# Counting the router's marks group by group on TensorE, without GpSimd's additions

## The edit

GpSimd's `add_marks` and its last addition go. TensorE counts the marks of groups 0 to 5 and `same_before` ahead of the second layer of expert 3, and groups 6 and 7 where it counted everything before, ahead of expert 5 (`HELD` is 5). `same_before` is made by GpSimd as it was.

```diff
-SUMMED = 5
+COUNTED = 6
...
-            def add_marks(g):
-
-                pool.wait_ge(cmp_done, g + 1)
-                need(pool, sum_done, g - 1)
-                PT(cmp[:, 0, :, :], cmp[:, 0, :, :], cmp[:, g, :, :], ALU.add).then_inc(sum_done, 1)
-
...
-            add_marks(1)
-            add_marks(2)
 
             pool.wait_ge(same_done, 1)
             PT(same_before[:, :, :], same[:, :, :], tri.unsqueeze(1).to_broadcast([P, E, P]), ALU.mult).then_inc(before_done, 1)
-            for g in range(3, SUMMED):
-                add_marks(g)
-            pool.wait_ge(before_done, 1)
-            pool.wait_ge(sum_done, SUMMED - 1)
-            PT(cmp[:, 0, :, :], cmp[:, 0, :, :], same_before[:, :, :], ALU.add).then_inc(sum_done, 1)
...
             for e in range(3, E):
+                if e == 3:
+
+                    pe.wait_ge(gsub_done, 4)
+                    pe.wait_ge(cmp_done, COUNTED)
+                    for g in range(COUNTED):
+                        count(cmp[:, g, :, :], first=(g == 0))
+                    pe.wait_ge(before_done, 1)
+                    count(same_before)
                 if e == HELD:
-
-                    pe.wait_ge(gsub_done, 4)
-                    pe.wait_ge(sum_done, SUMMED)
-                    count(cmp[:, 0, :, :], first=True)
-                    for g in range(SUMMED, G - 1):
+                    for g in range(COUNTED, G - 1):
                         pe.wait_ge(cmp_done, g + 1)
                         count(cmp[:, g, :, :])
                     pe.wait_ge(cmp_done, G)
```

More of the change, by code:

```diff
@@ L281, in build @@
             "gate_step gsub_done gexp_done prob_done padj_done")
-        own_mm, own_copied, cmp_done, sum_done, same_done, before_done, count_mm, wgt_done = sems(
-            "own_mm own_copied cmp_done sum_done same_done before_done count_mm wgt_done")
+        own_mm, own_copied, cmp_done, same_done, before_done, count_mm, wgt_done = sems(
+            "own_mm own_copied cmp_done same_done before_done count_mm wgt_done")
         stat2, vpe2_done, rstd2_done, xnm_done, g_mm, gT_done = sems("stat2 vpe2_done rstd2_done xnm_done g_mm gT_done")
```

## What the kernel has to compute

```python
gate = jax.nn.softmax(tok @ Wgate.T, axis=-1)
k_cap = bs // E                                # 1024 // 8 = 128
vals, idx = jax.lax.top_k(gate.T, k_cap)
w = vals.T
...                                            # experts on the chosen tokens: fc1, gelu, fc2
y = y * w[..., None]
tok = tok.at[idx_flat].add(y.reshape(-1, d))
```

## Where the time went without the edit

| | |
|---|---|
| time, median of 2 runs | 166.62 us (166.53 to 166.72) |
| profiled execution: time | 165.82 us |
| profiled execution: span of the slowest core | 164.0 us |
| PE (TensorE) busy | 139.7 us (85%), 1904 matmuls |
| DVE (VectorE) busy | 124.2 us (76%), 265 instructions |
| ACT (ScalarE) busy | 111.0 us (68%), 248 instructions |
| POOL (GpSimd) busy | 45.1 us (28%), 64 instructions |
| chain that ended last | PE 42%, DVE 27%, issue 13%, ACT 9%, DMA 5% |

### One profiled run, no edit

One profiled execution on the slowest core, in us unless ns is written; L12 is line 12 of the kernel. 1 busy time (PEld: TensorE's weight loads), 2 busy tenths in 40 slices (PEclk: granted clock), 3 DMA queues, 4 the chain that ended last, 5 costly groups with the idle time before them and its releaser, 6 DMA issues.

```text
span 164.0 us, 4806 instructions; the slowest of 8 cores (158.8 to 164.0 us)
## 1 busy us (share of the span) xinstructions
PE 139.7 (85%) x1904; PEld 97.8 (60%) x1904; DVE 124.2 (76%) x265; ACT 111.0 (68%) x248; POOL 45.1 (28%) x64
## 2 busy tenths in 40 slices
PE   7389999998499999887899887890799799999982
PEld 5233758764446647447467385870799757666742
DVE  0488769969338898999989989899889953333484
ACT  3113787977177989599799775991659848778370
POOL 1227903020007033059040101665559011110000
PEclk9955799999659999999999999998589999999999
DMA  3899998899800000000000000000000000000000
GB/s 105 110 342 278 328 299 295 241 363 360 288 28 0 4 0 4 0 4 10 0 4 0 4 0 4 4 0 0 4 0 0 8 0 0 0 4 0 0 4 16
DMA packets 3054, 12.75 MB, mean 78 GB/s; under 512 B 596, under 2 KB 1112, under 8 KB 2520
## 3 DMA queue, kind: packets, MB, share of 16 engines
q1 hardware_dynamic: 3032, 12.45, 24.5%
HBM read 12.38 MB, written 0.07 MB: 76 GB/s over the span
## 4 chain that ended last, share of the span: by engine, by line
PE 42%; DVE 27%; issue 13%; ACT 9%; DMA 5%; POOL 1%; SPq 1%; DVEq 0%; ACTq 0%
PE PS_ALL L1035 11%; DVE cmp L774 6%; PE PS_ALL L1028 5%; DMA wqk<-in_wqk 5%; PE PS_ALL L1048 4%; PE PS_ALL L1248 3%; DVE ss L693 3%; DVE smx L730 2%; DVE qkn L701 2%; ACT sq L468 2%; DVE prob L763 2%; ACT kT L496 2%; DVE mx L723 2%; PE PS_ALL L1377 2%; PE PS_ALL L1352 1%
## 5 line engine op out<-in xcount | busy, mean ns | idle before, releaser
L1035 PE MATMUL PS_ALL<-wqk,hT 128*128 128x512 f32 x64 | 37.5, 689 | 0.3 <-POOL wqk L359 0.2
L693 DVE TENSOR_REDUCE ss<-sq 128x8 f32<-128x512 f32 x32 | 21.3, 681 | 8.2 <-ACT sq L468 8.0
L1048 PE MATMUL PS_ALL<-early,qkn 128*128 128x128 f32 x128 | 20.1, 291 | 4.3 <-issue 2.8
L701 DVE TENSOR_TENSOR qkn<-PS_ALL,rstd 128x512 f32<-128x512 f32 x32 | 22.0, 687 | 2.3 <-ACT rstd L480 2.0
L1048 PEld LDWEIGHTS PS_ALL<-early,qkn 128*128 128x128 f32 x128 | 15.9, 152 | 12.1 <-issue 8.8
L468 ACT ACTIVATE sq<-PS_ALL 128x512 f32<-128x512 f32 x32 | 18.2, 592 | 4.3 <-PE PS_ALL L1035 4.0
L353 POOL TENSOR_TENSOR smx<-smx,rden 128x512 f32<-128x512 f32 x6 | 6.3, 1047 | 47.9 <-DVE rden L737 47.9
L496 ACT ACTIVATE kT<-PS_ALL,early 64x512 f32<-64x512 f32 x24 | 18.3, 766 | 0.8 <-PE PS_ALL L1048 0.7
L1035 PEld LDWEIGHTS PS_ALL<-wqk,hT 128*128 128x128 f32 x64 | 11.5, 216 | 7.2 <-issue 3.7
L488 ACT ACTIVATE qT<-PS_ALL,early 128x512 f32<-128x512 f32 x16 | 11.8, 772 | 5.4 <-PE PS_ALL L1048 5.2
L774 DVE TENSOR_TENSOR cmp<-wout_nat,padj 128x1024 bf16<-128x1024 f32 x8 | 13.6, 1704 | 0.1
(11 more groups left out here) (212 smaller groups left out, 272.4 us busy)
## 6 DMA issues: line engine op xcount, KB each, us to landing
fc<-in_fc SPq DMA_DIRECT2D x2, 2048.0 KB, 31.8
mid_sb<-in_mid SPq DMA_DIRECT2D x1, 1666.0 KB, 18.5
rows_sb<-in_rows SPq DMA_DIRECT2D x1, 1286.0 KB, 23.7
wqk<-in_wqk SPq DMA_DIRECT2D x4, 256.0 KB, 8.0
mid_sb<-in_mid SPq DMA_DIRECT2D x1, 512.0 KB, 9.3
wout_nat<-in_wout_nat SPq DMA_DIRECT2D x1, 512.0 KB, 10.1
wv_nat<-in_wv_nat SPq DMA_DIRECT2D x1, 512.0 KB, 11.2
wv<-in_wv SPq DMA_DIRECT2D x1, 512.0 KB, 12.0
```

Source lines behind the costliest of these rows:

```text
L693: V.tensor_reduce(ss[:, 8 * c:8 * (c + 1)], sq[:, c % 2, :].rearrange("p (h d) -> p h d", d=HD), AX.X, ALU.add).then_inc(ss_done, 1)
L701: V.tensor_tensor(heads(qkn[:, cs]), heads(qk_bank(c)), over(rstd[:, 8 * c:8 * (c + 1)], 8, HD), ALU.mult).then_inc(qkn_done, 1)
L1035: M(qk_bank(c), hT[:, P * g:P * (g + 1)], wqk[:, CH * c:CH * (c + 1)], start=True, stop=True).then_inc(qk_mm, 1)
L1048: last = TR(heads_bank(g, r)[:, P * j:P * (j + 1)], qkn[:, CH * r + P * j:CH * r + P * (j + 1)], ident)
```

## Timing with the edit

Change in run time: -3.0%.

The changed kernel takes 161.4 us (median of 12 runs, 159.66 to 162.27) against 166.3 us for the kernel before (10 runs, 165.32 to 167.19). The ratio is 0.9696, 95% interval 0.9651 to 0.9742: faster by 3.0%. The profiled execution took 160.64 us, the span of its slowest core is 158.8 us.

What follows compares the result with a forecast made beforehand. VectorE was taken to set the order of the work, held up by GpSimd's additions over SBUF. The gain was 6.1 - 1.2 - 0.3 = 4.6 us, all on the path that sets the end: 162.0 us, range 160.9 to 163.7.

Steps and rivals of the forecast that it cites:

- The four that were priced: VectorE: compare 3.08 to 1.22 us (1.86), first normalisation to about 0.2 (1.7), compare at 122.48 us (1.2), last normalisation (1.3).
- the part that was to reach TensorE directly: TensorE, idle 5.23 us until VectorE had the gate logits' maxima: the first 3.6 us of VectorE's gain reach it directly.
- the last normalisation: VectorE's normalisation of 128x8 elements, 1.48 us, read as falling into one of four GpSimd additions; 1.3 us to be gained.
- The term that was too small: VectorE's whole gain from two compares and two normalisations no longer held up by GpSimd's additions: 6.1 us.
- The columns: TensorE's counting, 72 columns in place of 32: the 40 added cost 1.2 us, most ahead of expert 3's second layer.
- 0.3 us because TensorE becomes the bound: Before the last eight columns TensorE's idle 0.83 us goes away, making TensorE the bound: another 0.3 us off the gain.
- The clock: TensorE may also keep its clock once its idle 5.23 us shrink; no size given, left out of the sum.
- The forecast's way to the other side: VectorE's long operations wait on the triangular product or ScalarE's copies and stay; only columns' 1.2 us remain: 168 us; no separate chance.

## Afterwards

### Why the prediction held, and which of its terms were mis-sized

**The cause.** The forecast was that GpSimd's additions hold VectorE up over SBUF, that taking them away shortens VectorE's long operations to what they need alone, and that this reaches the end of the kernel. It is the main cause of the measured 166.3 to 161.4 us. With the five additions put back into a tile that nobody reads, and everything else as after the change, the stretch from the normalised tokens to the last weighted expert output went from 25.7 back to 31.56 us, to 0.02 us on every core, which is its length in the kernel before. With the additions taken out of the kernel before and nothing put in their place (the marks of four groups and the tie marks then go uncounted), it fell to 24.52 us. The removal is thus worth 7.04 us in this stretch.

**Which operations are held up.** Before the change a compare begun 0.12 us behind the start of an addition of 2.12 us ended 1.08 us after that addition's end. A reciprocal (0.18 us) and a reduction of 128x512 elements (0.68 us) beside additions kept their lengths: all the operations that grew longer have two inputs in SBUF. The Trainium skill, "SBUF — State Buffer", section "SBUF: two separate sides", calls the port pair that VectorE and GpSimd share "an **exclusive lock**, not a bandwidth split": one of the two gets it for its whole instruction and the other waits, if VectorE's operation has two SBUF inputs and GpSimd's reads SBUF. The traces agree with it in these numbers.

**The single operations.** The four that were priced came out as said: two compares from 3.08 and 2.43 to 1.22 us, two normalisations from 1.91 to 0.18 and from 1.48 to 0.17 us. Together they are the 6.1 us of the forecast. So did the part that was to reach TensorE directly: its idle time of 5.23 us is 1.66 us, 3.57 us less. The forecast read the long operations as falling into four additions that start between 105.0 and 120.8 us. For the last normalisation that reading was off: it had met a fifth, GpSimd's last (123.97 to 126.89 us), which the change takes away too.

**The term that was too small.** VectorE's whole gain was put at these 6.1 us. It was 7.1: the last compare ends 20.8 us behind the start of the stretch instead of 27.9. Left out were the product that scales the softmax of the last group, which also met an addition (1.32 to 0.68 us), and two waits of VectorE on a TensorE that had fallen behind at half clock (0.38 and 0.35 us); against them stands a new wait of 0.50 us for ScalarE's exponential.

**The columns.** The 40 columns that TensorE counts more than before were priced at 1.2 us on the path. Without them (the kernel before with the additions away) the stretch is 1.15 us shorter than after the change. The forecast also took off 0.3 us because TensorE becomes the bound. That term was wrong. TensorE does become the bound, VectorE now waits 0.98 us for the last count, but this is the columns' cost already counted, not another one. So the sum is 7.04 - 1.15 = 5.9 us in the stretch, where 4.6 was forecast.

**From 5.9 to 4.9.** The whole kernel gained 4.9 us by the medians, 5.1 by the ratio (3.04% of 166.3). In the profiled executions the slowest core entered the stretch 0.6 us later after the change (101.3 instead of 100.7 us), which is the difference between the 5.9 us and the 5.2 us of the spans. These are single executions, and the start of the stretch lies about 5 us apart between the cores of one, so the 0.6 us is not shown to come from the change. On two of eight cores the stretch was also 1.4 us longer than on the others: there TensorE's granted clock was 0.79 instead of 1.00 over the 8 us behind the remaining 1.7 us of idle time. That the forecast of 162.0 us lies so near is in part luck: a gain too small by 1.3 us in the stretch met a kernel in which not all of it comes through.

**The clock.** It was named and left out of the sum. With TensorE kept at work in its idle 5.2 us and all else as before, the stretch shortened by only 0.47 us and the time did not change (ratio 0.9986, 0.9938 to 1.0035), because the later additions held VectorE up just as long. But with only the first two additions put back into the changed kernel such a lost clock cost 1.4 to 2.6 us, more on the cores where it stayed low longer. It was hidden, not small.

**The rivals.** The forecast's way to the other side was that the long operations wait for something else, GpSimd's triangular product or ScalarE's copies, so that only the columns' cost is left: 168 us. The four priced operations became short though both of these stayed, and long again when the additions came back unread. The rival was right for one other compare: it took 2.03 us before and 2.04 us after the change beside the triangular product, and with the product left out as well it took the 1.22 us of the others. That what went was a wait for GpSimd's sum falls by the same unread additions: nobody waited for them, and the whole cost was back.

What was not tried: the last three additions alone, and where the 95 to 103 us ahead of the stretch vary between cores and runs. So how the 7.04 us are shared between early and late additions is open; the first two alone give back 4.9 to 6.2 us, against the 5.88 us that the change took off.

### What to carry to other kernels

Look for the same instruction with two lengths in one profile: an operation of 1.22 us that sometimes takes 3.08 us isn't slow, it waits without showing idle time, and its end tells for whom. Moving work to an idle GpSimd isn't free while VectorE works on two SBUF operands; here 40 cheap columns on the busiest engine (1.15 us) were the better place for additions that cost 7.04 us. Remove such a load as a whole: here the first two of five additions left in cost the whole kernel as much as all five (ratio 0.9989, 0.9938 to 1.0039).

### What the runs showed of the hardware that was not expected

- The holding up is mutual. An addition of 2.12 us that met a running compare took 3.04 us, and ended 1.99 us after the compare's end; the compare after it ended 1.08 us after the addition's. Four such steps followed one another in 6 us of the kernel before, so even an operation of 0.17 us took 1.48 us.
- TensorE's clock fell in places that differed from core to core. Behind 5.24 us of idle time the granted clock fell to half (1.2 GHz) on all eight cores of the kernel before (0.50 in the stretch from 115.7 to 120 us). Behind 1.66 us of idle time at the same place it fell on two of eight after the change and on none of eight with the additions taken out of the kernel before; behind 0.83 us on none. Where it fell, eight matmuls took 2.08 us instead of 1.16.

The granted clock of core 2 of the kernel before, by windows (window, length, busy us and instructions of PE, PEld, DVE, ACT and POOL, granted clock, DMA share, GB/s):

```profile
109.00:113.00 4.00, 1.48 (x48) 1.27 (x44) 3.90 (x6) 1.65 (x3) 2.31 (x2) 1.00 0.00 0
113.00:115.70 2.70, 0.00 (x0) 0.02 (x1) 2.67 (x6) 0.73 (x2) 1.54 (x2) 0.62 0.00 0
115.70:120.00 4.30, 4.29 (x49) 4.24 (x50) 3.75 (x12) 2.54 (x6) 1.79 (x1) 0.50 0.02 4
```
